# Group norm's small VectorE operations, six with per-partition scalar operands in place of eight

**Profile.** How to read it: one execution, slowest core, us unless ns; L and a number is a source line. 1 busy time by engine, 2 the same in 40 slices (tenths; PEclk the granted TensorE clock), 3 DMA queues, 4 the chain that set the end, 5 groups by cost and what they waited for, 6 DMA issues and landing times.

```text
span 479.0 us, 7402 instructions
## 1 busy us (share of the span) xinstructions
PE 428.2 (89%) x2535; PEld 365.5 (76%) x2535; DVE 338.3 (71%) x575; ACT 246.4 (51%) x433; POOL 209.3 (44%) x151
## 2 busy tenths in 40 slices
PE   2877898999999999999999999999999159999996
PEld 2655787987798788789878887888889157888884
DVE  3689798579848884984889488758744653766764
ACT  1665565465556555644755565556552502544451
POOL 0463364525434442645254354425512242566552
PEclk9999999999999999999999999999999555987999
DMA  5900000000000000000000000000014000111122
GB/s 184 387 37 0 1 1 0 1 0 0 0 0 0 0 0 0 0 0 0 0 0 0 0 0 0 0 2 0 1 30 99 1 1 0 45 44 44 44 89 88
DMA packets 4799, 13.17 MB, mean 28 GB/s; under 512 B 1488, under 2 KB 2128, under 8 KB 4432
## 3 DMA queue, kind: packets, MB, share of 16 engines
q1 hardware_dynamic: 3488, 12.32, 7.3%
q10 hardware_dynamic: 1296, 0.66, 0.5%
HBM read 8.78 MB, written 4.19 MB: 27 GB/s over the span
## 4 chain that ended last, share of the span: by engine, by line
PE 65%; DVE 21%; issue 6%; ACT 6%; DMA 1%; POOL 1%; DVEq 1%; ACTq 0%
PE PS L355 57%; PE PS L414 6%; DVE ETL L1058 3%; ACT E L784 3%; DVE NMX L1043 3%; DVE GS L972 3%; DVE GS L988 3%; DVE STAT L959 1%; ACT ETH L793 1%; PE PS L440 1%; PE PS L493 1%; DVE VL L1063 1%; DMA X<-in_x 1%; DVE K L1308 1%; DVE XTL L1063 1%
## 5 line engine op out<-in xcount | busy, mean ns | idle before, releaser
L1395 POOL TENSOR_TENSOR E<-E,RI 128x1024 f32<-128x1024 f32 x64 | 122.3, 1910 | 173.9 <-DVE RI L1048 173.8
L784 ACT ACTIVATE E<-PS,NMX 128x1024 f32<-128x1024 f32 x64 | 71.6, 1119 | 50.1 <-DVE NMX L1043 50.1
L793 ACT ACTIVATE ETH<-PS 128x512 fp32r<-128x512 f32 x128 | 69.5, 595 | 46.1 <-PE PS L414 46.1
L1058 DVE TENSOR_TENSOR ETL<-PS,ETH 128x512 fp32r<-128x512 f32 x128 | 81.9, 681 | 7.2 <-ACT ETH L793 7.2
L1043 DVE TENSOR_REDUCE NMX<-PS 128x1 f32<-128x1024 f32 x64 | 78.0, 1219 | 2.8 <-PE PS L355 1.1
L414 PE MATMUL PS<-MISC,E 128*128 128x128 f32 x512 | 67.1, 274 | 5.2 <-DVE ETL L1058 3.2
L414 PEld LDWEIGHTS PS<-MISC,E 128*128 128x128 f32 x512 | 58.7, 140 | 16.6 <-issue 4.7
L355 PE MATMUL PS<-ETH,VH 128*128 128x512 f32 x128 | 55.2, 431 | 0.1
L355 PE MATMUL PS<-ETH,VL 128*128 128x512 f32 x128 | 50.4, 394 | 0.0
L355 PE MATMUL PS<-ETL,VH 128*128 128x512 f32 x128 | 50.0, 391 | 0.0
L1037 DVE SCALAR_TENSOR_TENSOR QL<-PS,BQS,QH 128x512 fp32r<-128x512 f32 x16 | 11.6, 751 | 43.7 <-ACT QH L778 43.7
(11 more groups left out here) (188 smaller groups left out, 880.5 us busy)
## 6 DMA issues: line engine op xcount, KB each, us to landing
X<-in_x SPq DMA_DIRECT2D x7, 512.0 KB, 7.9
out<-X SPq DMA_DIRECT2D x7, 512.0 KB, 2.6
E<-in_gam SPq DMA_DIRECT2D x1, 1488.4 KB, 8.8
SYN<-in_syn SPq DMA_DIRECT2D x1, 1264.0 KB, 12.4
R<-in_ana SPq DMA_DIRECT2D x1, 1138.0 KB, 5.2
X<-in_x ACTq DMA_DIRECT2D x1, 512.0 KB, 4.6
out<-X SPq DMA_DIRECT2D x2, 256.0 KB, 2.0
MISC<-in_misc SPq DMA_DIRECT2D x1, 258.0 KB, 4.2
```

The source lines that it names most:

```text
L784: act.activation(E[:, (t % 4) * N:(t % 4 + 1) * N], s_bank(t), ACT.Exp, bias=NMX[:, t % 2:t % 2 + 1], accum_out=RS[:, t % 4:t % 4 + 1]).th ...
L793: act.activation(et[:, h, 4 * k:4 * k + 4, i * P:(i + 1) * P], bank(ET_BANK + k).rearrange("p (j n) -> p j n", j=4), ACT.Copy).then_inc(s[ ...
L1058: TT(etl[part], bank(ET_BANK + k).rearrange("p (j n) -> p j n", j=4), eth[part].bitcast(F32), ALU.subtract).then_inc(s["v_lo"], 1)
L1395: TT(e, e, RI[:, t % 4:t % 4 + 1].broadcast_to([P, N]), ALU.mult)\
```

**Old kernel.**

| | us |
|---|---|
| median of 3 runs | 476.98 |
| the runs | 476.16, 476.98, 483.36 |
| span of the profiled execution, first to last instruction | 479.0 |
| PE busy | 428.2 (89%) |
| DVE busy | 338.3 (71%) |
| ACT busy | 246.4 (51%) |
| POOL busy | 209.3 (44%) |

**Reference program.**

```python
xg = x.reshape(b, GROUPS, c // GROUPS, h, w)
mu = xg.mean(axis=(2, 3, 4), keepdims=True)
var = xg.var(axis=(2, 3, 4), keepdims=True)
hn = ((xg - mu) * jax.lax.rsqrt(var + EPS)).reshape(b, c, h, w)
hn = hn * norm_w[None, :, None, None] + norm_b[None, :, None, None]
q = _conv1x1(hn, wq, bq).reshape(b, c, n)      # k and v alike
...
att = jax.nn.softmax(att, axis=2)
out = jnp.einsum('bcj,bij->bci', v, att).reshape(b, c, h, w)
return x + _conv1x1(out, wp, bp)
```

**Modification.**

`group_norm_a` and `group_norm_c` each lose one instruction. GD = GM × GM + variance becomes one tensor-scalar operation, whose only tensor input is GM and whose two scalar operands are the one-element columns GM and MV[:, 1]. GS = (GM + channel mean) × GA becomes one tensor-scalar operation in the same way, and it waits for GA. The counts of `v_gn` go from eight to six for each image, and every wait on it, on TensorE, VectorE and GpSimd, is renumbered. Nothing is moved to another place in the order.

```diff
             def group_norm_variance(n, bk_):
-                pe.wait_ge(s["v_gn"], 8 * n + 3)
+                pe.wait_ge(s["v_gn"], 6 * n + 2)
...
-                dve.wait_ge(s["v_gn"], 8 * n + 1)
-                TT(GS[:], GM[:], GM[:], ALU.mult).then_inc(s["v_gn"], 1)
-                dve.wait_ge(s["v_gn"], 8 * n + 2)
-                TT(GD[:], GS[:], MV[:, 1:2], ALU.add).then_inc(s["v_gn"], 1)
+                dve.wait_ge(s["v_gn"], 6 * n + 1)
+                TS(GD[:], GM[:], GM[:, 0:1], MV[:, 1:2], ALU.mult, ALU.add)\
+                    .then_inc(s["v_gn"], 1)
...
                 TS(GA[:], GD[:], VEC[:, 0:1], None, ALU.mult).then_inc(s["v_gn"], 1)
-
-                TT(GS[:], GM[:], MV[:, 0:1], ALU.add).then_inc(s["v_gn"], 1)
-                dve.wait_ge(s["v_gn"], 8 * n + 6)
-                TT(GS[:], GS[:], GA[:], ALU.mult).then_inc(s["v_gn"], 1)
-                dve.wait_ge(s["v_gn"], 8 * n + 7)
+                dve.wait_ge(s["v_gn"], 6 * n + 4)
+                TS(GS[:], GM[:], MV[:, 0:1], GA[:, 0:1], ALU.add, ALU.mult)\
+                    .then_inc(s["v_gn"], 1)
+                dve.wait_ge(s["v_gn"], 6 * n + 5)
                 TS(GB[:], GS[:], -1.0, VEC[:, 1:2], ALU.mult, ALU.add).then_inc(s["v_gn"], 1)
-                dve.wait_ge(s["v_gn"], 8 * n + 8)
+                dve.wait_ge(s["v_gn"], 6 * n + 6)
```

More of the change, by code:

```diff
@@ L376, in _ @@
             pe.wait_ge(s["v_wpt"], 1)
-            pe.wait_ge(s["v_gn"], 4)
+            pe.wait_ge(s["v_gn"], 3)
             pe.wait_ge(s["d_vec"], 16 * 6)
@@ L642, in image @@
                             if nxt:
-                                pe.wait_ge(s["v_gn"], 8 * b + 12)
+                                pe.wait_ge(s["v_gn"], 6 * b + 9)
                             else:
@@ L1380, in rstd @@
             def rstd(n):
-                pool.wait_ge(s["v_gn"], 8 * n + 4)
+                pool.wait_ge(s["v_gn"], 6 * n + 3)
                 TT(GD[:], GS[:], MINUS_HALF[:], ALU.pow).then_inc(s["g_gn"], 1)
```

**Predicted.** TensorE was taken as the bound, idle in each image for GD and V low. Terms 5.7 + 5.2 + 1.9 = 12.8 us off 476.98 gave 464.2 us, range 461.5 to 470 (forecast's own 461.5 to 468).

**Outcome.** Change in run time: -3.4%.

| | kernel before | changed kernel |
|---|---|---|
| median of 4 runs, us | 476.62 | 461.15 |
| the runs, us | 476.16, 476.25, 476.98, 483.36 | 459.38, 460.88, 461.43, 466.93 |
| span of the profiled execution, us | 479.0 | 457.6 |
| GM of image 0 to GM of image 1, us | 36.15 | 33.82 |
| GM to GM in the loop, mean of 5, us | 43.60 | 41.28 |

The changed kernel is faster: ratio 0.9662, 95% interval 0.9630 to 0.9695, or 16.1 us of 476.62. The slowest run of each, some 5 us and more above its others, is left out of the ratio. The forecast was 464.2 with a range from 461.5: the direction and the place were right, the gain was larger than the 12.8 us of the sum, and the time fell just under the range.

A forecast was written before the change was run, and what follows sets the result against it.

The forecast's parts named there:

- the 12.8 us of the sum: Predicted total gain: 5.7 us (GD wait) plus 5.2 us (V low wait) plus 1.9 us (image 0).
- What bounds, and that the two operations were held: TensorE, busiest engine, bounds; two one-element VectorE operations, means 1641 and 1570 ns, end with GpSimd's `scale`, held by it.
- The new operation's duration: One-element tensor-scalar beside a running `scale`: taken as not held, 0.20 us plus an estimated 0.05.
- both margins: Time to spare before TensorE needs the results in the loop: 0.90 us at GD, 0.7 us at V low.
- The first and the second wait: TensorE's waits for GD and V low, images 1 to 6: both go, 5.7 and 5.2 us together.
- Image 0, 1.9 us: Image 0: the stall moves to `hn`, held until `scale` ends at 42.0; `hn` comes 1.9 us earlier, reaching TensorE.
- The rest, nothing: Image 7, image 0's own group norm (under 0.3 us), `hn` in the loop and renumbered waits: put at nothing.
- a held tensor-scalar (0.12): Rival, chance 0.12: the one-element tensor-scalar still waits for GpSimd; 1.4 us gained, 475.6 us.
- one wait only (0.06): Rival, chance 0.06: ACT's copy of V or `residual` arrives last, so 5.2 us stay; 469.4 us.
- a falling clock in the loop (0.03): Rival, chance 0.03: denser TensorE work drops its clock to 1.2 GHz in the loop; 482 us.
- The low end of the range, 461.5: Fastest time allowed: `hn` of image 0 free and some of the waits behind it gone as well.
- two upper ends, 468 and 470: 468: forecast's own range, both margins half spent on unseen waits; 470: full range, including the one-wait case.

The follow-up runs named there:

- the kernels with one place each: Kernel before with only GD made by one operation: 472.77 us, ratio 0.9836; with only the product GS made by one operation: 474.96 us, ratio 0.9882.
- the kernel with eight operations: Kernel before, all eight operations kept, but each of the four reading two SBUF tensors takes one as a per-partition scalar: 463.23 us, ratio 0.9615.

**Why the prediction was right in kind and too small.**

*What bounds, and that the two operations were held:* right. Eight operations with one tensor each gave the whole gain, and one operation with two elements gave the hold back.

*The new operation's duration:* taken as 0.25, measured 0.27, far inside both margins.

*The first and the second wait, 0.95 and 0.87 us an image:* this is the step that failed, by the size of the term; that the two waits go was right. The sum took the printed idle time before an instruction as what a wait costs. It is 1.23 and 1.10 us, as the kernels with one place each show. The missing part can be read in the two timelines of TensorE. From the start of the transposes to the matmul on GD it was 116.33 - 114.34 = 1.99 us before and is 110.63 - 109.76 = 0.87 after. The transposes last 1.04, so without a wait the next matmul begins 0.17 before their end, and the printed idle time starts only at that end: 0.96 + 0.17 = 1.13, which is the difference of 1.99 and 0.87 up to rounding. The pair of matmuls itself then took 0.38 us before and 0.28 after, another 0.10. In the second place it is 1.90 against 0.87, 1.03, and 0.66 against 0.60 for the transposes, 0.06. Together 2.31 us an image where the sum had 1.82; times six that is 2.9 us, nearly all of the 3.3 us between the sum's 12.8 and the ratio's 16.1.

*Image 0, 1.9 us:* measured 2.33 (36.15 to 33.82), both executions at a clock of 1.00 there. The first wait and the move of the stall to `hn` came as forecast: `hn` started at 40.71, 1.75 us long, ended at 42.46 beside a `scale` that ended at 41.90. It needed 0.56 us after that and not the 0.81 that I had added, and so it ended 2.25 us earlier than before and not 1.9.

VectorE's `hn`, then GpSimd's `scale`:

```profile
40.71 1.75 DVE L1011 TENSOR_SCALAR T<-X,GA,GB 128x1024 f32<-128x1024 f32 x1
```

```profile
40.01 1.89 POOL L1393 TENSOR_TENSOR E<-E,RI 128x1024 f32<-128x1024 f32 x1
```

*The rest, nothing:* for the loop right, TensorE is busy for 240.00 of 240.00 us. By the trace the change is worth 2.33 + 5 × 2.32 + 2.31 = 16.2 us, and the ratio's 16.1, with 14.5 to 17.6 by its interval, agrees.

*What is not the change's:* the profiled spans differ by 21.4 us, 5 more than the ratio gives. The way from the last GM to the small chain shrank by 2.92, 0.6 more than an image's saving, and from there to the end by 4.7. The 0.6 goes with TensorE's clock and is taken up by the held operation behind `params`, which lasts 2.04 us before and 2.60 after: from the last GM to K the way shrank by 2.36. Of the 21.4 us, 5.2 lie behind K, where the mean clock was 0.82 before and 0.88 after. In the 4 us ahead of `params` it was 0.74 before and 1.00 after; before, then after:

```profile
371.00:375.00 4.00, 2.07 (x29) 1.75 (x28) 1.31 (x4) 2.53 (x4) 0.62 (x1) 0.74 0.01 2
```

```profile
354.00:358.00 4.00, 2.18 (x31) 1.86 (x30) 1.25 (x4) 2.52 (x4) 0.00 (x0) 1.00 0.01 2
```

From `params` to the end the mean was 0.84 in the changed kernel and 0.79 in the kernel with eight operations, which has the same instructions there and took 104.90 us in place of 99.01. So a difference of this size comes without the change; the changed kernel, then the one with eight:

```profile
358.58:457.60 99.02, 79.82 (x491) 67.84 (x491) 65.41 (x123) 40.09 (x84) 51.24 (x46) 0.84 0.11 43
```

```profile
360.00:464.90 104.90, 85.72 (x491) 72.76 (x491) 65.48 (x123) 40.01 (x84) 51.41 (x46) 0.79 0.10 41
```

*The rivals:* a held tensor-scalar (0.12), one wait only (0.06) and a falling clock in the loop (0.03) did not happen. The low end of the range, 461.5, had `hn` in mind and not the size of the waits; with 2.31 us for the two waits of an image the sum would have been 13.9 + 1.9 and the forecast 461.2. The prediction names two upper ends, 468 and 470, and gives no working for the 468; the result lies under the low end with either.

**What to carry to other kernels.**

Where a short VectorE operation ends with a GpSimd instruction, count its SBUF tensors. With one element per partition, taking one of two as a per-partition scalar freed it here; a tensor-scalar of two elements was held all the same. With more elements, putting one of the two tensors into PSUM freed it. Look for such holds by their equal ends, everywhere in the kernel; here a third one, 4.39 us on TensorE's path, was worth another 3.8 us, and a fourth is still there. And price a wait of TensorE from start to start against the same pair of instructions where nothing waits, not by the idle time printed before it.

**What the runs showed of the hardware that I had not expected.**

- One more element changes the kind of a VectorE operation: 0.27 us with one element per partition, 1.87 us with two, beside the same GpSimd instruction; the two-element operation took 0.29 us with no such instruction beside it.
- The last stretch takes 99 to 106 us with the same instructions, by how long TensorE stays at its lower clock level after the small chain, in which it is nearly idle (1.95 of 16.00 us busy from 355 to 371 us in the changed kernel). In some executions the clock also drops in image 0, to 0.77 between 30 and 45 us in the kernel with `hn` moved, and to 0.89 in the repeated execution of the changed kernel, where image 0 took 34.98 us in place of 33.82. That is more than the difference between some of the kernels here; what decides it stays open.
